# Second layer of a graph network: gathered rows and index columns in a ring of eight groups in place of four

### What is the reference?

```python
def _gcn_conv(x, edge_index, edge_weight, W, b):        # second layer
    row, col = edge_index + self loops
    w = [edge_weight, ones]
    deg = segment_sum(w, col); dinv = rsqrt(deg) where deg > 0
    norm = dinv[row] * w * dinv[col]
    h = x @ W
    return segment_sum(h[row] * norm[:, None], col) + b

h = relu(layernorm(x)); x = x + lightgcn(h)              # first: three hops
h = relu(layernorm(x)); x = x + relu(_gcn_conv(h, ...))  # second
h = relu(layernorm(x)); x = x + sage(h)                  # third
h = relu(layernorm(x)); x = x + message_network(h, edge_attr)  # fourth
```

### What does the change do?

Rows and index columns get a second set of slots, `u` = 0 for even turns and 1 for odd turns. GpSimd's first two turns are written out ahead of its loop, and its loop does two turns at a time. ScalarE copies the index columns of two turns ahead of the stage, and those of turn b during block b in place of block b + 1. Arrivals are counted by one semaphore for each group of a turn in even turns and another in odd turns, so the fourth layer, which uses the even ones, waits for smaller counts. The one-hot columns stay a ring of four groups.

```diff
-        idx = sb("idx", [P, Q, G], I32)
+        idx = sb("idx", [P, 2, Q, G], I32)
...
-        rows1 = pair[:, 0:Q * G * D].rearrange("p (q j d) -> p q j d", q=Q, j=G)
-        onehot1 = pair[:, Q * G * D:Q * G * (D + GW)].rearrange("p (q j w) -> p q j w", q=Q, j=G)
+        rows1 = pair[:, 0:2 * Q * G * D].rearrange("p (u q j d) -> p u q j d", u=2, q=Q, j=G)
+        onehot1 = pair[:, 2 * Q * G * D:Q * G * (2 * D + GW)].rearrange("p (q j w) -> p q j w", q=Q, j=G)
...
+        gathered_odd = [sem(f"gathered_odd{q}") for q in range(Q)]
...
-            def gathers(g, rows, slot_free):
-
-                pool.wait_ge(table_stored, 32 * (g + 1))
-                with pool.Fori(0, (IT1, IT)[g]) as it:
+            def gather(row, index, done):
+
+                pool.sem_inc(gathers_begun, 1)
+                pool.indirect_dma_start(out=row, out_offset=None, in_=table,
+                                        in_offset=bass.IndirectOffsetOnAxis(ap=index, axis=0)).then_inc(done, 16)
+
+            def gather_round1(it, u):
+                for q in range(Q):
+                    pool.wait_ge(idx_ready[q], it + 1)
+                    if not (isinstance(it, int) and it < 2):
+                        pool.wait_ge(seg_done[q], it)
+                    for j in range(G):
+                        gather(rows1[:, u, q, j, :], idx[:, u, q, j:j + 1], (gathered, gathered_odd)[u][q])
+
+            def gathers1():
+
+                pool.wait_ge(table_stored, 32)
+                for it in range(2):
+                    gather_round1(it, it)
+                with pool.Fori(1, IT1 // 2) as ii:
+                    for u in range(2):
+                        gather_round1(ii * 2 + u, u)
...
-        def copy_idx(it, q):
-            nc.scalar.copy(idx[:, q, :], src_i[:, bass.ds(it * (Q * G) + q * G, G)]).then_inc(idx_ready[q], 1)
+        def copy_idx(it, q, u=0):
+            nc.scalar.copy(idx[:, u, q, :], src_i[:, bass.ds(it * (Q * G) + q * G, G)]).then_inc(idx_ready[q], 1)
...
-            for q in range(Q):
-                copy_idx(0, q)
+            for it in range(2):
+                for q in range(Q):
+                    copy_idx(it, q, it)
...
-            def next_idx1(it, q):
-                act.wait_ge(seg_done[q], 1 + it)
-                copy_idx(it, q)
+            def next_idx1(it, q, u):
+                act.wait_ge(seg_done[q], it)
+                copy_idx(it, q, u)
...
-            def idx_behind(b, q):
+            def idx_behind(b, u, q):
                 if q:
-                    if not (isinstance(b, int) and (b < 2 or b - 1 >= IT1)):
-                        next_idx1(b - 1, q - 1)
-                elif not (isinstance(b, int) and b < 3):
-                    next_idx1(b - 2, Q - 1)
+                    if not (isinstance(b, int) and (b < 2 or b >= IT1)):
+                        next_idx1(b, q - 1, u)
+                elif not (isinstance(b, int) and (b < 3 or b - 1 >= IT1)):
+                    next_idx1(b - 1, Q - 1, 1 - u)
...
-            def group_sums(it, q):
-                pe.wait_ge(gathered[q], (it + 1) * (16 * G))
+            def group_sums(it, turn, u, q):
+                pe.wait_ge((gathered, gathered_odd)[u][q], turn * (16 * G))
                 pe.wait_ge(onehot_ready[q], it + 1)
...
-                        group_sums(bb * 2 + (u - 2), q)
+                        group_sums(bb * 2 + (u - 2), bb, u, q)
```

More of the change, by code:

```diff
@@ L1117, in pool_link, with gathers3 @@
                 pool.wait_ge(pool_chain, pool_links[0])
-            def gathers(g, rows, slot_free):
-                pool.wait_ge(table_stored, 32 * (g + 1))
-                with pool.Fori(0, (IT1, IT)[g]) as it:
+            def gather(row, index, done):
[16 more added lines that the diff above has]
+                        gather_round1(ii * 2 + u, u)
+            def gathers3():
+                pool.wait_ge(table_stored, 64)
+                with pool.Fori(0, IT) as it:
                     for q in range(Q):
-                        pool.wait_ge(idx_ready[q], g * IT1 + it + 1)
-                        slot_free(it, q)
-                        pool.sem_inc(gathers_begun, 1)
+                        pool.wait_ge(idx_ready[q], it + (IT1 + 1))
+                        rows_transposed(it, q)
                         for j in range(G):
[L1128 to L1135, removed]
+                            if not (q in MADE and j == 2):
+                                gather(X[:, q, j, 0:D], idx[:, 0, q, j:j + 1], gathered[q])
             def rows_transposed(it, q):
@@ L1183, in on_gpsimd @@
                 chunk_distance(c)
-            gathers(0, rows1, rows_summed)
+            gathers1()
             pool.wait_ge(ev("adjacency_over"), 1)
@@ L1191, in on_gpsimd @@
                                channel_multiplier=1).then_inc(ev("chooser_ready"), 1)
-            gathers(1, X, rows_transposed)
+            gathers3()
         def steps(eng, stages, between=lambda s: None):
@@ L1300, in keep_block @@
                     if k % 2:
-                        more(b, k // 2)
-            def idx_behind(b, q):
+                        more(b, buf, k // 2)
+            def idx_behind(b, u, q):
                 if q:
-                    if not (isinstance(b, int) and (b < 2 or b - 1 >= IT1)):
-                        next_idx1(b - 1, q - 1)
-                elif not (isinstance(b, int) and b < 3):
-                    next_idx1(b - 2, Q - 1)
+                    if not (isinstance(b, int) and (b < 2 or b >= IT1)):
+                        next_idx1(b, q - 1, u)
+                elif not (isinstance(b, int) and (b < 3 or b - 1 >= IT1)):
+                    next_idx1(b - 1, Q - 1, 1 - u)
             for b in range(4):
@@ L1552, in group_sums @@
                 for j in range(G):
-                    op = nc.tensor.matmul(seg[0:D, q % 2, 0:GW], rows1[:, q, j, :], onehot1[:, q, j, :],
+                    op = nc.tensor.matmul(seg[0:D, q % 2, 0:GW], rows1[:, u, q, j, :], onehot1[:, q, j, :],
                                           start=(j == 0), stop=(j == G - 1))
@@ L1635, in turn_rows @@
                 if q in MADE:
-                    pe.wait_ge(gathered[q], it * (16 * G - 16) + (16 * G * IT1 + 16 * G - 16))
+                    pe.wait_ge(gathered[q], it * (16 * G - 16) + (16 * G * IT1 // 2 + 16 * G - 16))
                     pe.wait_ge(rows_chosen, it * NM + (MADE.index(q) + 2))
                 else:
-                    pe.wait_ge(gathered[q], (it + (IT1 + 1)) * (16 * G))
+                    pe.wait_ge(gathered[q], (it + (IT1 // 2 + 1)) * (16 * G))
                 pe.wait_ge(edges_loaded[q], (it + 1) * 16)
@@ L2126, in dense_path @@
         return {'chunk_start': chunk_start, 'load_edges': load_edges, 'load_bases': load_bases, 'pad_edges': pad_edges, 'early_done': early_done, 'sync': on_sync, 'gpsimd': on_gpsimd, 'scalar': on_scalar, 'tensor': on_tensor, 'vector': on_vector}
-SHARED = {"ow_ready0": "pr_high", "ow_ready1": "pr_middle", "ow_ready2": "keys_loaded0", "ow_ready3": "keys_loaded1",
+SHARED = {"sum_ps2": "gathered_odd3", "ld_w": "gathered_odd2", "h_L2": "gathered_odd1", "fills": "gathered_odd0", "ow_ready0": "pr_high", "ow_ready1": "pr_middle", "ow_ready2": "keys_loaded0", "ow_ready3": "keys_loaded1",
           "rstd_in": "senders_ready", "rstd_out": "rows_made", "self_out": "rows_chosen", "self_kept": "keys_split",
```

### Where does the old version spend its time?

One profiled execution on the slowest core, in us unless ns is written; L12 is line 12 of the kernel. 1 busy time (PEld: TensorE's weight loads), 2 busy tenths in 40 slices (PEclk: granted clock), 3 DMA queues, 4 the chain that ended last, 5 costly groups with the idle time before them and its releaser, 6 DMA issues.

```text
span 1184.8 us, 27291 instructions
## 1 busy us (share of the span) xinstructions
PE 1041.2 (88%) x7006; PEld 719.0 (61%) x7006; DVE 856.4 (72%) x2837; ACT 391.3 (33%) x827; POOL 606.6 (51%) x769
## 2 busy tenths in 40 slices
PE   2789886999789988888867969999999999999995
PEld 1466654455357766666663656677777777777773
DVE  6999998745798876777555685666667667667665
ACT  2577776011143222222201333233333333333321
POOL 4454342000055777777700037777767777677750
PEclk9799998999889999999968969999999999999997
DMA  3000002300020111111170065556555555565541
GB/s 62 1 0 0 0 0 92 154 1 1 1 46 17 25 27 26 25 25 26 26 241 5 18 181 133 136 136 134 125 132 136 131 128 134 131 133 129 132 111 28
DMA packets 142551, 88.47 MB, mean 75 GB/s; under 512 B 98717, under 2 KB 120794, under 8 KB 142378
## 3 DMA queue, kind: packets, MB, share of 16 engines
q1 hardware_dynamic: 124168, 70.31, 22.0%
q0 software_dynamic: 16960, 17.40, 8.6%
q10 hardware_dynamic: 1378, 0.22, 0.1%
HBM read 75.51 MB, written 12.35 MB: 74 GB/s over the span
## 4 chain that ended last, share of the span: by engine, by line
PE 61%; POOL 12%; DVE 11%; issue 9%; ACT 3%; DMA 1%; ACTq 1%; DVEq 0%; SPq 0%; POOLq 0%
POOL pair L1130 12%; PE seg L1502 10%; PE seg L1617 9%; PE big L1653 8%; PE seg L1661 7%; PE big L1430 5%; PE seg L1671 5%; PE big L1643 4%; ACT A L1242 2%; PE big L1654 2%; PE seg L1613 2%; PE seg L1543 2%; PE seg L1441 1%; PE big L1532 1%; DVE acc_mem L1902 1%
## 5 line engine op out<-in xcount | busy, mean ns | idle before, releaser
L1130 POOL DMA_INDIRECT A<-table,idx x338 | 329.0, 973 | 139.9 <-issue 122.0
L1130 POOL DMA_INDIRECT pair<-table,idx x192 | 188.8, 983 | 209.7 <-issue 198.4
L1430 PE MATMUL big<-acc_mem 128*128 128x500 f16 x416 | 122.5, 407 | 24.5 <-DVE acc_mem L1902 10.8
L1242 ACT CAST A<-big 128x500 f32 x208 | 125.3, 603 | 45.8 <-PE big L1433 23.6
L1365 ACT COPY A<-big 128x512 f32<-128x512 f32 x104 | 60.7, 584 | 235.1 <-PE big L1643 235.1
L1661 PEld LDWEIGHTS seg<-A 128*128 128x128 f32 x832 | 109.4, 192 | 37.0 <-issue 34.1
L1502 PE MATMUL seg<-A,acc_mem 128*128 128x512 f16 (+1 forms) x525 | 107.4, 360 | 25.1 <-DVEq L2030 16.9
L1298 ACT COPY A<-big 128x500 f32<-128x500 f32 x112 | 64.5, 576 | 187.7 <-PE big L1532 187.7
L1902 DVE TENSOR_SCALAR acc_mem<-iota_r,acc_mem 128x500 f16<-128x500 f16 x416 | 122.2, 356 | 2.1 <-PE big L1433 1.1
L1617 PE MATMUL seg<-A 128*128 128x384 f16 (+1 forms) x624 | 121.7, 339 | 0.0
L1653 PE MATMUL big<-A 128*128 128x512 f32 x208 | 106.6, 594 | 2.4 <-DMA A<-pr_table 2.4
(11 more groups left out here) (255 smaller groups left out, 1572.1 us busy)
## 6 DMA issues: line engine op xcount, KB each, us to landing
A<-drel_flat SPq DMA_DIRECT2D x104, 252.0 KB
A<-in_edge_attr_dram SPq DMA_DIRECT2D x103, 128.0 KB
spilled_adjacency<-A SPq DMA_DIRECT2D x1, 7074.0 KB, 18.3
A<-spilled_adjacency SPq DMA_DIRECT2D x6, 1152.0 KB, 11.7
A<-table,idx POOLq DMA_INDIRECT x338
A<-in_src_dram SPq DMA_DIRECT2D x78, 64.0 KB
A<-pr_table SPq DMA_DIRECT2D x104, 31.5 KB
pair<-table,idx POOLq DMA_INDIRECT x192
```

The source lines that it names most:

```text
L1130: pool.indirect_dma_start(out=rows[:, q, j, 0:D], out_offset=None, in_=table, in_offset=bass.IndirectOffsetOnAxis(ap=idx[:, q, j:j + 1], a ...
L1242: nc.scalar.copy(A[:, :, bass.ds(bases[k], PW)], big[:, k % 4, 0:PC].rearrange("p (s d) -> p s d", d=PW)).then_inc(window_kept, 1)
L1430: nc.tensor.matmul(big[:, k % 4, 0:PC], hot_l[:, h, :, (2 * k + j) % 8], hot_r[:, 2 * (k % 4) + j, :], start=(j == 0), stop=(j == 1))
```

### What were the times without the change?

| | us |
|---|---|
| median of three runs | 1185.52 (1185.0 to 1185.85) |
| the profiled execution: its time | 1186.89 |
| the profiled execution: its span | 1184.8 |
| TensorE busy (matmul) | 1041.2 (88%) |
| VectorE busy | 856.4 (72%) |
| GpSimd busy | 606.6 (51%) |
| ScalarE busy | 391.3 (33%) |
| gathers of the second layer, busy on GpSimd | 188.8, 192 of them |

### Faster or slower?

Faster: a run takes 0.88% less time than it did.

The changed kernel takes 1175.03 us (median of 7 runs, 1174.83 to 1176.07) against 1185.29 us of the kernel before, timed beside it. The ratio is 0.9912, with a 95% interval of 0.9901 to 0.9923: 10.4 us less (0.0088 x 1185.3). The profiled execution took 1175.94 us with a span of 1174.1, against 1184.8 before.

What follows compares the result with a forecast made beforehand. The prediction took GpSimd's successive gathers to set the second layer's end, with later stages moving up with it. It summed 1185.5 - 11.2 + 0.5 = 1174.8 us, between 1172.5 and 1179.5.

Steps and rivals of the forecast that it cites:

- sets the end of the second layer: Second layer: GpSimd's gathers, 5.13 us for a group of four, set its end; TensorE's own pace is 4.07 us.
- one pause: Second layer, after the sixteenth gather: GpSimd waited from 355.0 to 365.4 us for an index column, 10.3 of 11.2 us idle.
- the deeper ring: Second layer, steady state: more slots bring nothing, since GpSimd's rate is unchanged.
- catch up near group 21 of 48: Second layer: TensorE, summing from 361.4 us at 4.1 us a group, then waits on arrivals every 5.13 us.
- the whole 11.2 us come through: Second layer: all GpSimd idling for index columns is saved, last gather starting at 578.8 us in place of 590.0.
- That pace: Second layer: GpSimd's steady interval between gathers, 1.28 us, from 244.9 us over 191 intervals.
- strongest rival: GpSimd's gathers lengthen to 1.36 us, adding 15 us, kernel at 1189 us; slower was given 0.03.
- added work: Four small index copies of 0.2 us, off the path, and GpSimd's longer unrolled body: about 0.5 us.
- the stages behind: Stages after the second layer hang on its end and move up with it; no separate size given.

### Why was the prediction right, and which term was off?

**What bounds the stage.** The prediction held that GpSimd, issuing one gather behind the other, sets the end of the second layer, and that TensorE is faster. This is right. With one gather of four left out the kernel took 1148.98 us, a ratio of 0.9682 to the kernel before, and TensorE needed 4.14 us for a group, without a gap, where arrivals come every 5.1 to 5.4 us in the changed kernel.

**Where the gain comes from.** It was put down to one pause: GpSimd stood still from 355.0 to 365.4 us, because the index columns of the second turn were copied only after the first group was summed. This is the main cause, and it is shown. With the index columns copied late again and all the rest of the change kept, the kernel took 1187.14 us, a ratio of 0.9999 (0.9987 to 1.001) to the kernel before, and the same 10.3 us pause was back. Thus the rest of the change is worth nothing without the early columns. The second set of row slots is needed beside them, though: with early columns but only four row slots GpSimd stood for 7.75 us until the first group's sum freed its slot, the stretch from the first to the last gather was 254.3 us (256.1 before, 247.5 in the changed kernel), and the ratio was 0.9954.

**Steady state.** The prediction said that the deeper ring brings nothing there, and that TensorE would catch up near group 21 of 48. TensorE's first wait for an arrival came at 442.6 us, after 19 groups, and from there a turn of 16 gathers takes 20.4 us, as before. This holds, too.

**The term that was off.** The prediction let "the whole 11.2 us come through". The stretch from the first to the last gather became shorter by only 8.6 us (256.1 to 247.5). Two things were missed:

- The 11.2 us were four waits that contain the 0.30 us that lies ahead of every gather; the removable part is 10.0 us (11.2 - 4 x 0.30). For the same reason a gather of the kernel before took 1.288 us from start to start, not 1.28.
- That pace was taken as fixed. It is 1.296 us in the changed kernel. A gather that overlaps one of VectorE's 128 x 1024 two-input instructions can get longer, up to 1.58 us against 0.94. In the changed kernel 70 gathers overlapped one and took 1.05 us in the mean, before 71 did and took 1.02. While TensorE does not yet wait for arrivals, a turn takes about 21.2 us in place of 20.4; without the pause GpSimd works through five turns in this phase in place of three. It cost 1.4 us. With these instructions cut to 8 lanes the stretch fell to 239.9 us (1.256 us for a gather), no turn took more than 20.3 us, and the ratio was 0.9863. The prediction had named longer gathers as its strongest rival, in a size (1.36 us) that did not come; that rival's own terms, 1174.8 + 15, add up to 1190 us and not to 1189.

On these longer gathers the Trainium skill, page "SBUF — State Buffer", section "Who interferes with whom", has a matching rule: a VectorE instruction with both inputs in SBUF contends with a GpSimd instruction that reads SBUF. The trace agrees, with 1.05 us for the gathers that overlap such an instruction against 0.96 for the others. The same section infers that `tensor_tensor` does not hold up the generation of a DMA's descriptors; the gathers measured here, which take their index column from SBUF, are held up by it, and the measurement decides.

**Why the total still fits.** The spans differ by 10.7 us: 8.6 in the stretch of gathers, less 1.1 because the first gather came later (333.9 and 335.0 us), and 3.2 behind the last gather (594.8 and 591.6 us to the end). The prediction had 0.5 us for added work and nothing for the stages behind, which were only to move up. No run shows that cost: with the longer body on GpSimd but the index columns late, the ratio was 0.9999. Whether the last two terms belong to the change is not shown. Over six profiles, one of each kernel, the first gather lies between 333.9 and 336.5 us, and the time behind the second layer's last group sum was 591.8 us before, 588.6 in the changed kernel, 589.9 with late index columns, 588.2 with early columns but four row slots, 589.9 with VectorE's instructions cut to 8 lanes and 591.2 with one gather of four left out. That does not follow the length of the second layer. It is not the chance of one execution alone either: with early columns and four row slots the stretch of gathers was 1.8 us shorter than before, and the median time 4.6 us. What these times go with is TensorE's granted clock behind the second layer, shown at the end. So 1175.03 against the forecast 1174.8 us is partly luck: the term for the pause was 2.6 us too large, and the 0.5 us of added work that was not seen and 2.1 us from the other stages made up for it.

### What carries over to other kernels?

Where a producer is slower than its consumer, look for the places where it stands still at the start of a stage. Here 10.0 us of such idle time taken away made the stage 8.6 us shorter. Every ring that the producer needs (the slots for the data and also the small operands that feed it, here the index columns) has to be deep enough to reach the consumer's first step, since the shallowest one decides: with either of the two at its old depth GpSimd still stood for 7.75 or 10.3 us. In the steady state the deeper ring brought nothing; there only fewer or shorter gathers helped. When a wait is to be removed, subtract the gap that every such instruction has anyhow, and check whether the producer's own instructions keep their length when they run at another time beside other engines.

### What did the runs show of the hardware?

- The issue of a gather on GpSimd has a floor of 0.94 us and a gap of 0.30 us. VectorE's 128 x 1024 instructions with two inputs in SBUF (0.69 us each) lengthen it, by up to 0.64 us for one gather (1.58 against 0.94). VectorE's `tensor_scalar` of 128 x 500, which runs beside most of the others, hardly does: with the wide instructions cut to 8 lanes, the 106 gathers that overlapped such a `tensor_scalar` took 0.956 us in the mean and the other 86 took 0.945.
- The granted clock of TensorE behind the second layer differs with the kernel. After the last group's sum TensorE is busy for 7 us with 50 products and idle for 2.7 us, in both kernels; then come the 50 products of the layer's output. In the timeline (start, duration, idle before), the kernel before and then the changed one:

```profile
602.75 10.93 PE L1572 MATMUL big<-w_sb,acc_mem 64*128 64x64 f32 x50 [2.73 <-DVE acc_mem L1772]
```

```profile
595.29 9.11 PE L1590 MATMUL big<-w_sb,acc_mem 64*128 64x64 f32 x50 [2.74 <-DVE acc_mem L1790]
```

The same fifty products take 10.93 us in the one and 9.11 in the other, 1.8 us of the 3.2 us between the two kernels behind the last gather. Before, the granted clock had fallen when they began; in the changed kernel it fell about two us after their start. In stretches of 1 us around the fall and of 10 us behind it (stretch, then each engine's busy us and count, granted clock, DMA share, GB/s), the kernel before:

```profile
602.00:603.00 1.00, 0.25 (x1) 0.25 (x2) 0.44 (x3) 0.00 (x0) 0.00 (x0) 0.72 0.92 300
603.00:613.00 10.00, 10.00 (x48) 10.00 (x49) 6.12 (x11) 0.00 (x0) 0.00 (x0) 0.50 1.09 362
```

and the changed kernel:

```profile
597.00:598.00 1.00, 1.00 (x8) 1.00 (x8) 0.60 (x1) 0.00 (x0) 0.00 (x0) 0.66 1.08 365
595.50:605.50 10.00, 8.90 (x50) 8.71 (x49) 7.69 (x13) 0.00 (x0) 0.00 (x0) 0.59 1.09 362
```

A granted clock of 0.50 is the level of 1.2 GHz throughout; 0.59 is a mean over both levels, 1.2 and 2.4 GHz. A second such stretch lies from 100 to 150 us behind the last group's sum, again before and then changed:

```profile
693.00:743.00 50.00, 38.43 (x220) 25.00 (x221) 33.61 (x110) 16.03 (x35) 35.62 (x37) 0.83 0.74 186
```

```profile
685.50:735.50 50.00, 38.00 (x232) 24.71 (x231) 34.84 (x118) 15.85 (x36) 37.11 (x39) 0.90 0.74 183
```

Over the six profiles the time behind the last sum goes with the clock granted in this stretch: 588.2 and 588.6 us at 0.90 (early columns with four row slots, and the changed kernel), 589.9 us twice at 0.86 (late index columns, and VectorE's instructions cut to 8 lanes), 591.2 and 591.8 us at 0.83 (one gather of four left out, and the kernel before). Why the clock falls earlier in some kernels was not tried, and stays open.
